# Issuing and splitting the first expert tiles' weights ahead of a block barrier

## What was changed

ScalarE, not SyncE, loads the weights of the first two tiles, as soon as the tile table is known. Still in `attend_linear`, behind the exponential of the softmax, ScalarE casts and VectorE subtracts the first tile's weights; in `experts` this is left out for tile 0. For that the two split buffers are allocated earlier. SyncE loads only the first tile's rows ahead of the barrier and the second tile's rows behind it. The first buffer, `keep`, is 16 words a partition longer. In the loop of `experts` ScalarE's wait for `gelued` stands ahead of all three copies instead of ahead of the third.

```diff
--- before.py
+++ after.py
@@ -127,7 +127,7 @@
         k.bank = [ctx.enter_context(nc.psum_tensor(f"bank{i}", [P, 512], F32)) for i in range(8)]
 
 
-        keep = region("keep", 10316 + TILES + EXPERTS - SEQS * RD + SEQS * EXPERTS)
+        keep = region("keep", 10332 + TILES + EXPERTS - SEQS * RD + SEQS * EXPERTS)
         k.HL = keep.take(SEQS, DL)
         k.H = k.HL[:, :, 0:D]
         k.w1 = keep.take(2, F0)
@@ -165,6 +165,8 @@
         with ExitStack() as left:
             WIDE = EXPERTS * FC * D + 2 * 2 * (F0 + FC) + EXPERTS * D + 2 * FC
             k.wide = Region(left.enter_context(nc.sbuf_tensor("wide", [P, WIDE], F32)), WIDE)
+            k.we_split = left.enter_context(nc.sbuf_tensor("expert_w1_split", [P, 2, 3, F0], F32R))
+            k.x_split = left.enter_context(nc.sbuf_tensor("expert_rows_split", [P, 2, 4, TT], F32R))
             with ExitStack() as right:
                 k.rows = Region(right.enter_context(nc.sbuf_tensor("rows", [P, SEQS * D], F32, side="right")),
                                 SEQS * D)
@@ -178,8 +180,6 @@
             with nc.sbuf_tensor("wz_b", [P, WZ], F32, side="right") as k.raw_b:
                 pass
             k.wz_low = both.enter_context(nc.sbuf_tensor("wz_low", [P, WZ], F32R, side="right"))
-            k.we_split = left.enter_context(nc.sbuf_tensor("expert_w1_split", [P, 2, 3, F0], F32R))
-            k.x_split = left.enter_context(nc.sbuf_tensor("expert_rows_split", [P, 2, 4, TT], F32R))
             experts(nc, k, A)
         k.rd = region("router_rows", SEQS * RD).take(SEQS, RD)
         attend(nc, k, A, both)
@@ -515,20 +515,22 @@
 
     def on_sync(sp):
         fill(sp, range(0, EXPERTS, 2))
+        sp.wait_ge(did, TILES_KNOWN)
+        row = sp.value_load(k.tile_row[0:1, 0:1], min_val=0, max_val=SLOTS - TT)
         sp.wait_ge(filled, 16 * EXPERTS)
-        sp.wait_ge(did, TILES_KNOWN)
-        e = [sp.value_load(k.tile_expert[0:1, t:t + 1], min_val=0, max_val=EXPERTS - 1) for t in range(2)]
-        load_weights(sp, e[0], 0)
         sp.wait_ge(k.scattered, 16 * SEQS)
-        for t in range(2):
-            row = sp.value_load(k.tile_row[0:1, t:t + 1], min_val=0, max_val=SLOTS - TT)
-            k.load_rows(sp, row, t)
-        load_weights(sp, e[1], 1)
+        k.load_rows(sp, row, 0)
 
     def on_scalar(act):
         fill(act, range(1, EXPERTS, 2))
+        act.wait_ge(did, TILES_KNOWN)
+        for t in range(2):
+            e = act.value_load(k.tile_expert[0:1, t:t + 1], min_val=0, max_val=EXPERTS - 1)
+            load_weights(act, e, t)
         act.wait_ge(did, SHIFTED)
         act.activation(ex, low, ACT.Exp).then_inc(exp_done, 1)
+        act.wait_ge(k.raw_dma[0], 48)
+        k.cast_weights(act, 0)
 
     def on_vector(dve):
         count = [0]
@@ -573,6 +575,8 @@
         dve.wait_ge(exp_done, 1)
         then(dve.tensor_reduce(total, ex, X, ALU.add))
         then(dve.reciprocal(k.pmax, total))
+        dve.wait_ge(k.w_high, 3)
+        k.subtract_weights(dve, 0)
 
     return on_sync, on_scalar, on_vector
 
@@ -622,7 +626,23 @@
         for half in range(2):
             eng.dma_start(k.raw[DB * half:DB * (half + 1), r, 1, 0:F0], A["w1b_e"][:, e, :]).then_inc(k.raw_dma[r], 16)
 
+    k.w_high, k.w_low = sem("c_w_high"), sem("c_w_low")
+
+    def cast_weights(act, r):
+
+        act.copy(k.we_split[:, r, 0, :], k.raw[:, r, 0, 0:F0]).then_inc(k.w_high, 1)
+        act.copy(k.we_split[:, r, 1, :], k.raw[:, r, 1, 0:F0]).then_inc(k.w_high, 1)
+        act.copy(k.b1_now[:, r, :], k.raw[:, r, 0, F0:F0 + FC]).then_inc(k.w_high, 1)
+
+    def subtract_weights(dve, r):
+
+        dve.tensor_tensor(k.we_split[:, r, 2, :], k.raw[:, r, 0, 0:F0], k.we_split[:, r, 0, :], ALU.subtract
+                          ).then_inc(k.w_low, 1)
+        dve.tensor_tensor(k.we_split[DB:P, r, 1, :], k.raw[DB:P, r, 1, 0:F0], k.we_split[DB:P, r, 1, :], ALU.subtract
+                          ).then_inc(k.w_low, 1)
+
     k.load_rows, k.load_weights = load_rows, load_weights
+    k.cast_weights, k.subtract_weights = cast_weights, subtract_weights
     route_sync, route_scalar, route_vector = routing(k, load_weights)
     CHOICES, SORTS = 5, 5
     SCATTER_LAG = 14
@@ -879,7 +899,8 @@
     PIECES, FIRST, HEAD = 8, 3, 7
     PIECE = WZ // PIECES
     t_in, x_high, x_low, u_in, gelued = (sem("c_" + n) for n in ("t_in", "x_high", "x_low", "u_in", "gelued"))
-    w_high, w_low, o_in, y_ready = (sem("c_" + n) for n in ("w_high", "w_low", "o_in", "y_ready"))
+    o_in, y_ready = sem("c_o_in"), sem("c_y_ready")
+    w_high, w_low = k.w_high, k.w_low
     AH, BH, AL, BL = range(4)
     BANKS = FC // 2
     bound = dict(min_val=0, max_val=EXPERTS - 1)
@@ -901,6 +922,7 @@
                     e = expert(sp, t)
                     wait(sp, w_low, 2 * t - 2)
                     k.load_weights(sp, e, j)
+                if live(t, 0, TILES, 1):
                     row = sp.value_load(k.tile_row[0:1, bass.ds(t, 1)], min_val=0, max_val=SLOTS - TT)
                     wait(sp, t_in, t - 1)
                     k.load_rows(sp, row, j)
@@ -951,13 +973,11 @@
         @block.scalar
         def _(act):
             for t, j, b in steps(act, TILES, 2, 2, HEAD):
-                if live(t, 0, TILES):
+                if live(t, 0, TILES, 1):
                     act.wait_ge(raw_dma[j], 48 * (b + 1))
                     wait(act, u_in, BANKS * (t - 1))
-                    act.copy(ws[:, j, 0, :], raw[:, j, 0, 0:F0]).then_inc(w_high, 1)
-                    act.copy(ws[:, j, 1, :], raw[:, j, 1, 0:F0]).then_inc(w_high, 1)
                     wait(act, gelued, BANKS * (t - 1))
-                    act.copy(b1[:, j, :], raw[:, j, 0, F0:F0 + FC]).then_inc(w_high, 1)
+                    k.cast_weights(act, j)
                 if live(t, 1, TILES):
                     s, r = t - 1, (j - 1) % 2
                     act.wait_ge(w_high, 3 * s + 3)
@@ -988,11 +1008,10 @@
         @block.vector
         def _(dve):
             for t, j, b in steps(dve, TILES, 2, 2, HEAD):
+                if live(t, 0, TILES, 1):
+                    dve.wait_ge(w_high, 3 * t + 3)
+                    k.subtract_weights(dve, j)
                 if live(t, 0, TILES):
-                    dve.wait_ge(w_high, 3 * t + 3)
-                    dve.tensor_tensor(ws[:, j, 2, :], raw[:, j, 0, 0:F0], ws[:, j, 0, :], ALU.subtract).then_inc(w_low, 1)
-                    dve.tensor_tensor(ws[DB:P, j, 1, :], raw[DB:P, j, 1, 0:F0], ws[DB:P, j, 1, :], ALU.subtract
-                                      ).then_inc(w_low, 1)
                     dve.wait_ge(x_high, t + 1)
                     dve.tensor_tensor(xt[:, j, AL:BL + 1, :], bank[3][:, :].rearrange("p (i n) -> p i n", i=2),
                                       xt[:, j, AH:BH + 1, :], ALU.subtract).then_inc(x_low, 1)
```

## What the kernel has to compute

```python
h = h + _L0_ffn_ref(_layernorm(h, axis=-1), Ws, bs, W1, b1, W2, b2)

def _L0_ffn_ref(x, Ws, bs, W1, b1, W2, b2):      # E, D, F = 8, 192, 768
    xt = x.reshape(-1, d)
    probs = softmax(xt @ Ws + bs)
    routes, prob_max = argmax(probs), max(probs)
    h = gelu(einsum('td,edf->etf', xt, W1) + b1[:, None, :])
    y = einsum('etf,efd->etd', h, W2) + b2[:, None, :]
    out = take_along_axis(y, routes[None, :, None], axis=0)[0]
    return out * prob_max[:, None]
```

## Where the time went without the edit

| | before |
|---|---|
| median of three runs | 1062.59 us (1059.52 to 1062.74) |
| the profiled execution's own time | 1060.69 us |
| its span | 1058.9 us |
| TensorE busy | 975.1 us (92%) |
| TensorE weight loads busy | 886.7 us (84%) |
| VectorE busy | 680.1 us (64%) |
| ScalarE busy | 628.0 us (59%) |
| mean granted TensorE clock | 0.965 |

### One profiled run, no edit

How to read it: one execution, slowest core, us unless ns; L and a number is a source line. 1 busy time by engine, 2 the same in 40 slices (tenths; PEclk the granted TensorE clock), 3 DMA queues, 4 the chain that set the end, 5 groups by cost and what they waited for, 6 DMA issues and landing times. The chain is left out here.

```text
span 1058.9 us, 23577 instructions
## 1 busy us (share of the span) xinstructions
PE 975.1 (92%) x7262; PEld 886.7 (84%) x7263; DVE 680.1 (64%) x1753; ACT 628.0 (59%) x2139; POOL 202.7 (19%) x403
## 2 busy tenths in 40 slices
PE   7989999259999995999999999999999999679998
PEld 6879988159999994888798989898989898559997
DVE  3825666523554432676887777878877777577765
ACT  2524444245665651676777777777777777575552
POOL 6512556600000002335111111111111110200000
PEclk9989999679999997999999999999999999889999
DMA  7642000376755531111000000000000000000001
GB/s 190 168 184 80 20 27 28 122 199 194 212 161 162 151 103 38 30 32 46 2 2 0 0 0 0 0 0 0 0 0 0 0 1 1 1 1 31 30 24 38
DMA packets 45469, 60.25 MB, mean 57 GB/s; under 512 B 12288, under 2 KB 36314, under 8 KB 44890
## 3 DMA queue, kind: packets, MB, share of 16 engines
q1 hardware_dynamic: 35754, 43.64, 14.0%
q0 software_dynamic: 4608, 9.44, 3.2%
q10 hardware_dynamic: 5040, 6.33, 1.7%
HBM read 43.71 MB, written 12.58 MB: 53 GB/s over the span
## 5 line engine op out<-in xcount | busy, mean ns | idle before, releaser
L1238 ACT ACTIVATE wz_a<-bank,attend_free 128x128 f32<-128x128 f32 x512 | 181.4, 367 | 115.9 <-DVE attend_free L1362 114.3
L1362 DVE TENSOR_REDUCE attend_free<-bank 128x4 f32<-128x512 f32 x128 | 88.0, 689 | 51.9 <-PE bank L1156 46.7
L1166 PE MATMUL bank<-tokens_turned,wz_high_and_b 128*128 128x256 f32 x384 | 109.2, 284 | 0.9 <-DVE tokens_turned L1401 0.9
L1169 PE MATMUL bank<-tokens_turned,wz_high_and_b 128*128 128x256 f32 x384 | 108.9, 284 | 0.0
L1167 PE MATMUL bank<-tokens_turned,wz_high_and_b 128*128 128x256 f32 x384 | 108.9, 284 | 0.0
L1168 PE MATMUL bank<-tokens_turned,wz_low 128*128 128x256 f32 x384 | 108.9, 284 | 0.0
L1170 PE MATMUL bank<-tokens_turned,wz_high_and_b 128*128 128x256 f32 x384 | 108.7, 283 | 0.0
L1238 ACT ACTIVATION_READ_ACCUMULATOR wz_a<-bank,attend_free 128x1 f32 x512 | 104.2, 204 | 0.0
L947 PE MATMUL bank<-wide,turned 128*128 x552 | 93.3, 326 | 0.0
L947 PEld LDWEIGHTS bank<-wide,turned 128*128 128x128 f32 x552 | 89.2, 190 | 0.0
L1122 POOL TENSOR_TENSOR attend_free<-attend_free,keep 128x1 f32<-128x1 f32 x64 | 12.6, 197 | 387.1 <-DVE attend_free L1295 387.1
(11 more groups left out here) (319 smaller groups left out, 2880.5 us busy)
## 6 DMA issues: line engine op xcount, KB each, us to landing
wide<-in_w1a_e SPq DMA_DIRECT2D x23, 387.0 KB, 3.5
wide<-in_w1b_e SPq DMA_DIRECT2D x46, 192.0 KB, 3.9
wide<-in_w_e SPq DMA_DIRECT2D x4, 1152.0 KB, 11.5
turned<-sorted_x SPq DMA_DIRECT2D x23, 192.0 KB, 3.2
sorted_y<-turned ACTq DMA_DIRECT2D x23, 192.0 KB, 3.2
out<-forward_free SPq DMA_DIRECT2D x32, 96.0 KB, 1.6
keep<-rows SPq DMA_DIRECT2D x16, 189.0 KB
wz_a<-in_wz SPq DMA_DIRECT2D x8, 204.0 KB, 3.5
```

The lines of the kernel that those rows point to most:

```text
L1166: pe.matmul(o, wz[:, 0, m], src[:, AH, :], start=True, stop=False)
L1169: pe.matmul(o, wz[:, 1, m], src[:, BH, :], start=False, stop=False)
L1238: ins = act.activation(probs[:, par, a, :], bank[i][:, S * p:S * (p + 1)], ACT.Exp, bias=neg[:, par, a:a + 1], accum_out=sums[:, par, a:a ...
L1362: dve.tensor_reduce(neg[:, par, HP * odd:HP * (odd + 1)], bank[odd][:, :].rearrange("p (a b) -> p a b", a=HP), X, ALU.max, negate=True).th ...
```

## A guess before measuring

The prediction took the seam before the expert block as bounded by SyncE's issues, with TensorE saturated behind it. 1062.6 us less 4.5 for the earlier first expert matmul, nothing for tile 1's rows or the shift, gave 1058.1, range 1054.0 to 1061.5.

## Measured

The kernel now needs 0.79% less time.

The changed kernel takes 1051.75 us, the median of five runs (1050.55 to 1054.76), against 1061.83 us (1057.48 to 1062.74) for the kernel before, the median of the three runs given above and two more. The ratio is 0.9921, with a 95% interval of 0.9893 to 0.995: faster by about 0.8%, where 0.4% was forecast.

What follows compares the result with a forecast made beforehand.

Steps and rivals of the forecast that it cites:

- The 64 bytes more move every later buffer; I expect no effect: All buffers behind the lengthened first one shift by 64 bytes; counted as nothing, with no profile row pricing it.
- That the seam between the two blocks was set by SyncE's issues, and that whatever the first expert matmul gains reaches the end: Between linear attention and experts TensorE idles about 20 us behind SyncE's weight loads; behind it TensorE is saturated, 59.55 of 60 us.
- 4.5 us for the seam: Between linear attention and the expert block, the first expert matmul was to run at 217.9 instead of 222.37, 4.5 us earlier.
- the start of tile 0's cast: Ahead of the barrier, ScalarE's cast of tile 0's weights was to follow the exponential ending at 210.6 and end at 212.3.
- ScalarE's issues: After its fills end at 204.38, ScalarE issues two tiles' weights, estimated at 2.2 us a tile, until 208.8.
- The barrier: Between VectorE's weight subtractions, ending at 214.3, and the first expert transpose at 215.0, priced at 0.76 us.
- the rows' path behind it: Between barrier and first expert matmul: transposes 1.09 us, row cast 0.69, row subtraction 0.69, about 0.4 of handovers.
- That tile 1's rows, now loaded behind the barrier, cost nothing: In the expert block, tile 1's rows are needed only after tile 0's matmuls, so nothing was counted for them.
- The rival, that the shift lengthens VectorE's wide work in the attention stage: 4% on 214 us of VectorE's subtract and reduce groups would cost 8.6 us, ending at 1066.7; slower had chance 0.07.

Runs made afterwards that it cites:

- the layout of 3,431 ns: Kernel before with empty 64-byte buffers ahead of and behind tokens_turned, moving it by 64 bytes, z and the free buffer by 128: 1056.9 us, one run.

## Afterwards

### Why the prediction was right in direction and half too small

What was measured has two causes of about equal size. The earlier start of the expert block gives 0.39% (the change without the 16 words: 1057.31 us against 1060.55, ratio 0.9961), and the 64 bytes by which the later buffers move give 0.43% (the 16 words alone: 1056.12 us against 1060.55, ratio 0.9957). The forecast, 4.5 us or 0.4%, had the first and priced the second at nothing.

- **"The 64 bytes more move every later buffer; I expect no effect": this is the step that failed.** The softmax attention became 4.3 us shorter with the change (480.9 to 476.6 us) and 4.4 with the 16 words alone, and it kept its 480.7 us when the change was made without them. Without this the forecast would have been close: the rest of the change is worth 3.2 us between medians.
- **That the seam between the two blocks was set by SyncE's issues, and that whatever the first expert matmul gains reaches the end: right.** Without the 16 words the seam, from the last matmul of linear attention's 65-row products to the first expert matmul, fell from 35.6 to 31.9 us, and the kernel by 3.2 us between medians. With the change it fell to 32.2.
- **4.5 us for the seam: right in kind, too large by 1.1.** It measured 3.4 between the two profiled executions. The term at fault is the start of tile 0's cast, taken as the end of the exponential with the weights long landed. ScalarE's issues, register loads included, took 2.65 us a tile (205.28 to 210.58 for two) instead of the estimated 2.2. Then the cast waited another 0.87 us for its weights, because a load landed in 5.4 us (median), not 4.2, beside the scatters and the other tile's weights. The barrier gave 0.4 us back (0.39 from the end of VectorE's last subtraction at 216.90 to the first transpose at 217.29, against 0.76), and the rows' path behind it 0.3 (2.6 us instead of 2.9). A cast on time would have gained little more: tile 0's rows, which SyncE issues only behind the last scatter, landed at 217.05. By these two times it is worth at most about 0.2 us, an estimate. The forecast had no term for that wait.
- **That tile 1's rows, now loaded behind the barrier, cost nothing: no cost seen.** They landed at 220.9, and TensorE went from tile 0's first matmuls to tile 1's transposes without a gap, at 225.99. Still 0.5 us of the gain were lost within the expert block (2.5 us earlier at its first matmul of this kind, 2.0 at its last). These matmuls ran at the lower granted clock (1.2 GHz) for 5.5 us (0.41 us each from 219.87 until 225.34) instead of 4.6 (222.37 until 226.99), which may be that loss; no run took it apart.
- **The rival, that the shift lengthens VectorE's wide work in the attention stage:** it named the right shift and the right stage, with the wrong engine and sign. VectorE's 512-wide reduction takes 690 ns after and 689 before, its subtraction 687 and 686. What changed is the distance between TensorE's own matmuls, which the durations of single instructions hardly show (median 282 ns to 280).

That the place of the attention stage's buffers is the cause is shown. Moving those buffers alone by 64 bytes in the kernel before brought the whole effect: a group of 30 matmuls went from 3,478 to 3,406 ns and the stage from 480.9 to 476.0 us, in one run. Most of it comes with `tokens_turned`, the split tokens that these matmuls read: two runs that differ in its address alone, by 64 bytes, took 3,473 and 3,406 ns a group.

Why a place is good is not shown. It is no rule on tokens_turned's start alone: at one and the same address of it a group took 3,431 ns or 3,406, depending on where z (the split products) and the free buffer behind it lie, and with all of them moved by 128 bytes it took 3,429. In the layout of 3,431 ns the same matmuls of the loop, at the same addresses, took 3,410 ns in some turns and 3,440 in others. All three buffers are written by ScalarE or VectorE in this stage, so a collision of their accesses with TensorE's reads would fit; that is argued, not shown.

The Trainium skill, "SBUF — State Buffer", section "SBUF: two separate sides", says that among the engines only the port pair shared by VectorE and GpSimd causes contention and that TensorE never waits on another engine there. The runs do not sit easily with it: TensorE's matmuls changed by 25 ns a group while their own operands stayed where they were. They do not tell whether the wait is at SBUF or elsewhere.

### What to carry to other kernels

A change that resizes an early buffer is two changes: give each its own run, since the shift of all later addresses can be worth as much as the idea. In a saturated stage, compare the distance between the starts of neighbouring matmuls, and a stage's first and last start, before believing that it was left alone; busy shares and durations hide a 2% change of pace. When a load is moved ahead, price its landing in the company it will have there, not by its landing where it was, and price every path that the step behind it waits for.

### What the runs showed of the hardware that was not expected

A 64-byte shift of buffers changes the pace of float32r matmuls of 128x256, each with its own weight load, at the full granted clock (2.4 GHz, 1.00 in the windows from 440 to 880 us): 119.9 ns apart on average before (3,478 over 29), 117.4 after (3,405 over 29). The place acts through several buffers together: 3,478, 3,473, 3,431, 3,429 and 3,406 ns a group were all measured with the same matmuls. The expert block's matmuls of the same shape did not react, though their buffers moved by the same 64 bytes with the 16 words alone: within their rows of 30 they start 119.6 ns apart on average with them and without them (median duration 283 ns in both).
